# Half of each expert's second product in three rounded passes, with the halves made by VectorE

### What does this kernel compute?

```python
diff = x[:, :, None, :] - keys
logits = -jnp.sum(diff * diff, axis=-1) + jnp.einsum('bld,ed->ble', x, rw) + rb
topv, topi = jax.lax.top_k(logits, TOP_K)              # 4 of 16
w = jax.nn.softmax(topv, axis=-1)
hidden = jax.nn.gelu(jnp.einsum('bld,efd->blef', x, w1) + b1, approximate=False)   # 512 per expert
exp_out = jnp.einsum('blef,edf->bled', hidden, w2) + b2
sel = jnp.take_along_axis(exp_out, topi[..., None], axis=2)
fused = jnp.sum(w[..., None] * sel, axis=2)
...
x = x + local_and_global_attention(xn) + fused         # layer 0
x = x + causal_attention(xn) + ternary_ffn(xn)         # layer 1, xn of the new x
```

### Which lines change?

Chunks 2 and 3 of each expert's second product become three float32r passes each: low half of the weights times high half of the hidden rows, high times high, high times low. VectorE makes all halves, in each step behind `gated` and ahead of the attention's work: the weights' halves by two casts and two subtractions of 128x128, each hidden chunk's by a cast and a subtraction of 128x512. The hidden halves lie in buffers that layer 1 uses later; the weights' halves have a buffer of their own. Chunks 0 and 1 stay as they were.

```diff
+SPLIT_EARLY = (2, 3)
+SPLIT_LATE = ()
+SPLIT_CHUNKS = tuple(sorted(SPLIT_EARLY + SPLIT_LATE))
+NSP = len(SPLIT_CHUNKS)
+HSLOTS = 4
...
+        w2_h, w2_l = (sb(n, [P, 2, NSP * P], F32R) for n in ("w2_h", "w2_l"))
...
+        def split_count(s, f):
+
+            if f in SPLIT_EARLY:
+                return s * NSP + len(SPLIT_LATE) + SPLIT_EARLY.index(f) + 1
+            return s * NSP + SPLIT_LATE.index(f) + 1
...
+        def half_slot(s, f):
+            return (s * NSP + SPLIT_CHUNKS.index(f)) % HSLOTS
...
+            def split_w2(s):
+
+                dve.wait_ge(w2_arrived[s % WBUF], 16 * (s // WBUF + 1))
+                if s >= 2:
+                    dve.wait_ge(chunk_done, (s - 1) * FC)
+                for k, f in enumerate(SPLIT_CHUNKS):
+                    ins = v.tensor_copy(w2_h[:, s % 2, k * P:(k + 1) * P], w2_f[:, s % WBUF, f * P:(f + 1) * P])
+                ins.then_inc(w2_high, 1)
+                dve.wait_ge(w2_high, s + 1)
+                for k, f in enumerate(SPLIT_CHUNKS):
+                    ins = v.tensor_tensor(w2_l[:, s % 2, k * P:(k + 1) * P], w2_f[:, s % WBUF, f * P:(f + 1) * P],
+                                          w2_h[:, s % 2, k * P:(k + 1) * P].bitcast(F32), ALU.subtract)
+                ins.then_inc(w2_ready, 1)
+
+            def split_hidden(s, f):
+
+                u, at = s * FC + f, half_slot(s, f)
+                dve.wait_ge(gelu_done, u + 1)
+                if s * NSP + SPLIT_CHUNKS.index(f) >= HSLOTS:
+                    back = s * NSP + SPLIT_CHUNKS.index(f) - HSLOTS
+                    dve.wait_ge(chunk_done, back // NSP * FC + SPLIT_CHUNKS[back % NSP] + 1)
+                v.tensor_copy(hid_h[:, at, :], hid_f[:, u % RING, :]).then_inc(hid_high, 1)
+                dve.wait_ge(hid_high, split_count(s, f))
+                v.tensor_tensor(hid_l[:, at, :], hid_f[:, u % RING, :], hid_h[:, at, :].bitcast(F32), ALU.subtract
+                                ).then_inc(hid_low, 1)
+
...
                 if s >= 2:
                     gated(s - 2)
+                if s:
+                    split_w2(s - 1)
+                    for f in SPLIT_EARLY:
+                        split_hidden(s - 1, f)
                 if s == 0:
                     raw_input()
...
             gated(E - 2)
+            split_w2(E - 1)
+            for f in SPLIT_EARLY:
+                split_hidden(E - 1, f)
...
-                pe.wait_ge(gelu_done, u + 1)
-                mm(bank(Y_BANK), w2_f[:, s % WBUF, f * P:(f + 1) * P], hid_f[:, u % RING, :], start=f == 0, stop=f == FC - 1
-                   ).then_inc(chunk_done, 1)
+                if f in SPLIT_CHUNKS:
+                    pe.wait_ge(w2_ready, s + 1)
+                    pe.wait_ge(hid_low, split_count(s, f))
+                    k, at = SPLIT_CHUNKS.index(f), half_slot(s, f)
+                    high, low = (w[:, s % 2, k * P:(k + 1) * P] for w in (w2_h, w2_l))
+                    mm(bank(Y_BANK), low, hid_h[:, at, :], start=f == 0, stop=False)
+                    mm(bank(Y_BANK), high, hid_h[:, at, :], start=False, stop=False)
+                    mm(bank(Y_BANK), high, hid_l[:, at, :], start=False, stop=f == FC - 1).then_inc(chunk_done, 1)
+                else:
+                    pe.wait_ge(gelu_done, u + 1)
+                    mm(bank(Y_BANK), w2_f[:, s % WBUF, f * P:(f + 1) * P], hid_f[:, u % RING, :], start=f == 0,
+                       stop=f == FC - 1).then_inc(chunk_done, 1)
```

More of the change, by code:

```diff
@@ L259, in build @@
             "gam_full tern_ready q1_ready")
+        (w2_high, w2_ready, hid_high, hid_low) = sems("w2_high w2_ready hid_high hid_low")
         (w1_high, w1_ready, h_full, gelu_done, chunk_done, prod_full, acc_done) = sems(
@@ L305, in build, with last_split @@
         N_ZEROED = 12
+        def split_count(s, f):
+            if f in SPLIT_EARLY:
+                return s * NSP + len(SPLIT_LATE) + SPLIT_EARLY.index(f) + 1
+            return s * NSP + SPLIT_LATE.index(f) + 1
+        def last_split(s):
+            return (s + 1) * NSP
+        def half_slot(s, f):
+            return (s * NSP + SPLIT_CHUNKS.index(f)) % HSLOTS
         @block.sync
@@ L797, in _ @@
                     weight_sums()
+                for f in SPLIT_LATE:
+                    split_hidden(s, f)
                 if s in (4, 5):
```

### What did one profiled run look like?

One profiled execution on the slowest core, in us unless ns is written; L12 is line 12 of the kernel. 1 busy time (PEld: TensorE's weight loads), 2 busy tenths in 40 slices (PEclk: granted clock), 3 DMA queues, 4 the chain that ended last, 5 costly groups with the idle time before them and its releaser, 6 DMA issues.

```text
span 253.7 us, 3131 instructions; the slowest of 8 cores (251.3 to 253.7 us)
## 1 busy us (share of the span) xinstructions
PE 230.2 (91%) x1132; PEld 155.3 (61%) x1132; DVE 123.0 (48%) x272; ACT 136.4 (54%) x203; POOL 60.8 (24%) x56
## 2 busy tenths in 40 slices
PE   8489998799999999999999999999987988949963
PEld 8347665476676666766766666664576454536732
DVE  2777652714437315234143152210278678757781
ACT  4516585767685686686766857755103306614610
POOL 6041021012303303213033033050500004731230
PEclk9957999999999999999999999999999799988997
DMA  5794193022035030244220211100000000000000
GB/s 122 185 315 157 57 299 104 1 85 83 0 137 163 34 83 5 81 89 160 85 81 1 85 17 67 41 1 3 0 0 0 3 0 0 0 1 3 10 1 10
DMA packets 7204, 16.30 MB, mean 64 GB/s; under 512 B 899, under 2 KB 1924, under 8 KB 6676
## 3 DMA queue, kind: packets, MB, share of 16 engines
q1 hardware_dynamic: 6724, 15.50, 20.1%
q10 hardware_dynamic: 464, 0.60, 1.3%
HBM read 15.93 MB, written 0.16 MB: 63 GB/s over the span
## 4 chain that ended last, share of the span: by engine, by line
PE 81%; DVE 9%; DMA 4%; issue 3%; ACT 2%; SPq 1%; ACTq 0%
PE ps L1017 22%; PE ps L1002 6%; PE ps L1118 6%; PE ps L1003 6%; PE ps L1004 6%; DMA wt_cls<-in_wt_cls 4%; PE ps L1297 4%; PE ps L1106 4%; PE ps L1236 3%; PE ps L1082 2%; PE ps L1083 2%; PE ps L1273 2%; DVE mx L866 2%; PE ps L1104 2%; PE ps L1092 1%
## 5 line engine op out<-in xcount | busy, mean ns | idle before, releaser
L1017 PE MATMUL ps<-hid_f,w_f 128*128 128x512 f32 x128 | 66.6, 606 | 2.5 <-issue 2.3
L469 ACT ACTIVATE hid_f<-ps,cols 128x512 f32<-128x512 f32 x64 | 42.5, 677 | 36.4 <-PE ps L1004 36.4
L374 POOL TENSOR_TENSOR w_l<-w_f,w_h 128x512 fp32r<-128x512 f32 x16 | 20.5, 1280 | 126.8 <-ACT w_h L420 126.8
L1002 PE MATMUL ps<-xh_t,w_l 128*128 128x512 f32 x64 | 44.4, 693 | 0.0
L458 ACT ACT_TABLE_LOAD x26 | 33.4, 1283 | 0.5
L768 DVE RECIPROCAL rs<-ps 96x8 f32<-96x8 f32 x12 | 2.4, 204 | 56.5 <-PE ps L1118 56.5
L1017 PEld LDWEIGHTS ps<-hid_f,w_f 128*128 128x128 f32 x128 | 21.4, 190 | 8.8 <-issue 6.2
L1003 PE MATMUL ps<-xh_t,w_h 128*128 128x512 f32 x64 | 25.6, 401 | 0.0
L1004 PE MATMUL ps<-xl_t,w_h 128*128 128x512 f32 x64 | 25.6, 400 | 0.0
L414 POOL TENSOR_TENSOR hid_l<-prob,hid_h 128x1024 fp32r<-128x1024 f32 x5 | 11.9, 2390 | 46.1 <-ACT hid_h L574 32.1
L1118 PEld LDWEIGHTS ps<-vals,prob 128*96 128x96 f32 x192 | 18.2, 165 | 6.1 <-issue 6.1
(11 more groups left out here) (237 smaller groups left out, 371.9 us busy)
## 6 DMA issues: line engine op xcount, KB each, us to landing
w_f<-in_w SPq DMA_DIRECT2D x32, 256.0 KB, 2.9
gate_b<-gates_scratch SPq DMA_DIRECT2D x4, 1024.0 KB, 7.3
cb<-in_c_b SPq DMA_DIRECT2D x1, 960.0 KB, 11.5
wts<-in_wts SPq DMA_DIRECT2D x1, 672.0 KB
turns<-in_c_rope SPq DMA_DIRECT2D x1, 512.0 KB, 11.6
x_in<-in_x SPq DMA_DIRECT2D x1, 256.0 KB, 4.0
wt_loc<-in_wt_loc ACTq DMA_DIRECT2D x1, 256.0 KB, 6.8
wt_cls<-in_wt_cls SPq DMA_DIRECT2D x1, 256.0 KB, 10.7
```

Source lines behind the costliest of these rows:

```text
L374: g.tensor_tensor(w1_l[:, e % 2, :], w1_f[:, e % WBUF, :], w1_h[:, e % 2, :].bitcast(F32), ALU.subtract).then_inc(w1_ready, 1)
L469: ins = nc.scalar.activation(hid_f[:, u % RING, :], bank(H_BANK + u % 2), ACT.Gelu, bias=b1[:, u:u + 1])
L1002: mm(dst, w1_l[:, s % 2, fs], xh_t[:, :], start=True, stop=False)
L1017: mm(bank(Y_BANK), w2_f[:, s % WBUF, f * P:(f + 1) * P], hid_f[:, u % RING, :], start=f == 0, stop=f == FC - 1).then_inc(chunk_done, 1)
```

### What were the times without the change?

| | |
|---|---|
| median of 3 runs | 255.72 us (255.44 to 256.17) |
| the profiled execution's own time | 255.49 us |
| span of its slowest core | 253.7 us (all cores: 251.3 to 253.7) |
| PE busy | 230.2 us, 91% of the span |
| ACT busy | 136.4 us, 54% |
| DVE busy | 123.0 us, 48% |
| POOL busy | 60.8 us, 24% |
| PE's share of the chain that ended last | 81% |
| of it, the second product (L1017) | 22% of the span |
| mean granted TensorE clock, all cores | 0.961 to 0.968 |

### What happened to the run time?

Slower: a run takes 1.7% more time than it did.

The kernel takes 260.1 us (median of 4 runs, 259.51 to 260.83) where the one before takes 255.9 us; the ratio is 1.0166, with a 95% interval of 1.0127 to 1.0204. It is slower by 4.2 us.

The account below looks back on a forecast made before the run. The prediction took TensorE to set the pace in the expert steps. From 255.72 us it subtracted 2.9 us gained there and added 0.5 us lost in the tail, giving 253.3 us, range 251.4 to 255.4 us.

Parts of the forecast that it names:

- account of the steady steps: Expert steps: TensorE sets the pace, 16 chunks save 0.18 us each, 2.9 us gained; VectorE's 3.3 us of halves fit.
- the last expert's halves: Tail: VectorE needs 3.3 us for them before TensorE's last three passes; about 0.3 us lost, 0.5 us with hand-overs.
- A rounded chunk is 0.18 us cheaper than a plain one: Second product on TensorE: three passes take about 0.70 us against 0.86 to 0.89 us plain, some 0.18 us less.
- the third chunk's saving (chunk 2): Between scores and transposes: in twelve steps it becomes a longer wait for VectorE's maxima; counts for experts 0, 13, 14 only.
- the fourth's (chunk 3): Behind the transposes: its saving of 0.18 us counts for experts 0 to 14.
- The sum of 2.9 us gained: Expert steps: of 18 counting chunks about two fall into early waiting steps, leaving 16 x 0.18 = 2.9 us.
- VectorE's new work fits into its idle time: Between gated sum and reciprocal in attention steps: 3.3 us of halves fit 4.7 us idle, with 1.4 us to spare.
- strongest way to a slower kernel: VectorE's block takes 5.3 us, delaying maxima 0.6 us in twelve steps: 7.2 us added, 260.5 us; chance of slower 0.10.

### Why was the prediction wrong?

It forecast 253.3 us, a gain of 2.4 us, and the kernel was 4.2 us slower. Its account of the steady steps held; it gave no term to a fall of TensorE's clock, which cost 3.3 us where it came, and put 0.5 us on the last expert's halves, which cost 2.8 us.

**The main cause of the slower time is a fall of TensorE's granted clock from its upper to its lower level, 1.2 GHz, near 48 us.** On three of the eight cores the clock was 0.51 for 6.6 us, the rounded passes started 0.43 us apart instead of 0.23, and the stretch from the first attention unit's scores to the second's took 14.7 us instead of 11.6; on the other five it took 11.4. In the trace of before no core had it. The time is that of the slowest core, so three of eight are enough. On the slowest core of the profile this stretch is 3.1 us longer than before, the ten steps behind it are 1.8 us shorter, and the tail, from the twelfth unit's scores to the sum over experts, is 2.6 us longer: together 3.9 of the 4.2 us. With eight small products put into the gap where TensorE waits 1.8 us for ScalarE's key rows, in step 2, and nothing else altered, the fall was gone from all eight cores and the kernel took 255.8 us instead of 260.1. The tail is the other loss and not much smaller: with the last expert left plain and the gap not filled, two runs took 256.0 and 256.1 us, and only both edits together brought a gain, at 253.6 us.

**Why it falls now.** Early on TensorE waits for other engines twice: ahead of the first chunk of expert 1 for VectorE's gated sum, and ahead of the first transposes for ScalarE's key rows. The two waits on core 0, before and then after:

```profile
36.97 1.10 PE L1017 MATMUL ps<-hid_f,w_f 128*128 128x512 f32 x2 [1.12 <-issue]
46.41 0.35 PE L1092 MATMUL ps<-cf,nm 96*128 96x96 f32 x2 [1.62 <-ACT k_st L519]
```

```profile
38.03 1.10 PE L1081 MATMUL ps<-hid_f,w_f 128*128 128x512 f32 x2 [1.44 <-issue]
47.48 0.36 PE L1156 MATMUL ps<-cf,nm 96*128 96x96 f32 x2 [1.78 <-ACT k_st L539]
```

For the first of them the profile names no releaser; the kernel waits there for the gated sum, which VectorE ends 0.1 us earlier. Both waits end at a time that TensorE does not set: the transposes start 4.89 us behind the first scores in both kernels. So shorter passes only make the waits longer, 1.12 to 1.44 us and 1.62 to 1.78. Over the 11.9 us that end with the second wait, TensorE was busy for 9.17 us before and 8.69 after (core 0 of each; length, then busy time of TensorE's matmuls, its weight loads, VectorE, ScalarE and GpSimd, and the clock):

```profile
34.50:46.40 11.90, 9.17 (x42) 5.84 (x41) 6.37 (x9) 7.59 (x14) 1.27 (x1) 1.00 0.12 45
```

```profile
35.60:47.50 11.90, 8.69 (x44) 5.96 (x42) 9.10 (x17) 7.59 (x14) 1.27 (x1) 1.00 0.26 103
```

With the gap filled it was 10.46 us. None of the 8 cores before and none of the 16 in the two profiles with the gap filled had the fall. Of the 22 cores with 8.69 us or so, in the three profiles with at least the first two experts' chunks rounded and the gap as it was, 11 had it. Like cores fared differently, so this figure alone does not decide it. That the longer waits are what brings the fall is inferred: the filled gap shows that a wait is needed for it, but no run lengthened the waits of the kernel before with its chunks left plain. The Trainium skill, "TensorE: Matmul & The Clock Gate", section "What's actually happening", has the gate set by how busy TensorE has been recently, and its monitor run free of the kernel's start. That is in line with those like cores, but no run here shows the monitor's phase.

The passes alone do not lower the clock. With the gap filled all 32 chunks were still rounded and the clock stayed; with only experts 0 and 1 rounded it fell on five cores, and the kernel took 257.0 and 258.3 us against 255.8 before.

**The last expert's halves were taken at 0.5 us lost and lost 2.8 us.** The prediction set 3.3 us for VectorE's halves of the last expert, from durations read elsewhere in the trace. They took 5.5 us, since here GpSimd works at the same time: its add stretched two small subtractions from 0.49 to 1.46 us and its memset stretched a cast from 0.42 to 1.86 us. TensorE waited 2.36 us for the first hidden half. On four cores the clock fell here too, at the end of that wait, and the tail took 28.0 instead of 27.4 us. With the last expert left plain it took 24.65 us, so halving that expert costs 2.8 us against plain chunks. Against the 25.4 us before, the loss is 2.0 us, as the rounded chunks of experts 12 to 14 gain 0.8 us there. The Trainium skill, "SBUF — State Buffer", section "Who interferes with whom", says that a VectorE cast in a two-port mode and a GpSimd instruction exclude each other for a whole instruction, and that a VectorE operation with two SBUF inputs is held up by a GpSimd one that reads SBUF. The trace agrees in its times: the subtractions ended 0.36 us behind the add's end, and the cast 0.29 us behind the memset's. The trace of before showed it too: the small cast of 96x8 took 0.17 us where GpSimd was idle and 0.65 us beside its add. The two durations that the prediction used, 0.42 and 0.69 us, came from a stretch where GpSimd was idle.

**A rounded chunk is 0.18 us cheaper than a plain one.** Nearly right: at the full clock passes start 0.23 us apart, as forecast, and the ten steps with one saved chunk each are 0.15 us shorter each.

**In the twelve steps with attention the third chunk's saving (chunk 2) is lost in the wait for VectorE's maxima, and the fourth's (chunk 3) counts.** Right in the main, though one of the twelve steps shows no such wait. A step went from 10.06 to 9.91 us (100.65 and 99.14 over ten), the saving of one chunk and not of two. The other went into the waits ahead of the transposes: for VectorE's maxima they rose from 3.5 us in nine steps to 5.3 us in ten, and the one for ScalarE's key rows by 0.16 us. The sum of 2.9 us gained was near: with the gap filled and the last expert plain, the parts show 2.5 us, and the kernel took 253.6 us, 0.9914 of before (0.9889 to 0.9938).

**VectorE's new work fits into its idle time.** Right in the steps: 3.0 us for 3.3 forecast, with 1.15 us or more of idle time left ahead of the reciprocal of each attention step. The prediction's strongest way to a slower kernel, slower casts that delay the maxima in every step, did not happen: the halves were slow only in the tail. Its 260.5 us is near the measured 260.1 us by luck.

### What carries over to other kernels?

Ahead of making TensorE's work shorter, look for the waits whose end TensorE does not set: a shorter pass turns into idle time there, and that idle time can cost the clock. Here the fall cost 3.3 us on the cores it hit, more than all the shorter passes had gained (2.5 us). Small unread products in such a wait cost no time here and kept the clock. With a metric of the slowest core, a fall that comes on some cores only still costs time: with just two experts rounded, the kernel took 1.2 and 2.4 us more than before. So read the granted clock of every core and not of one; and take the duration of VectorE's casts and subtractions from a stretch where GpSimd does what it will do beside them.

### What did the runs show of the hardware?

- TensorE's clock fell behind waits of 1.4 and 1.8 us, with TensorE busy for 8.69 of the 11.9 us ahead. In one program with one timeline it fell on some cores and not on others; with two experts rounded it came in two lengths, which cost 1.6 and 3.3 us.
- VectorE and GpSimd held each other up: a cast of 128x512 took 0.42 us alone and 1.86 us beside a GpSimd memset, which ended first, and GpSimd's two casts of 128x128 took 1.10 us beside VectorE's halves and 0.53 us in the kernel before.
